# Output stores on ScalarE's DMA queue, and the order of transfers at the two joints of a convolution and Fourier-mixing kernel

### What is the reference?

```python
x = x + _L0_conv_ref(_gn(x), gamma, beta, W)      # group norm, batch norm, sign, binary 3x3 convolution
t = _to_tokens(x)                                 # 3136 tokens of 64 channels per image
t = t + _L1_attn_ref(_ln_t(t), k, v)
t = t + _L1_ffn_ref(_ln_t(t), sigma, phi, M_u, M_phi_plus, M_phi_minus, log_weights, gumbel)
# _L1_ffn_ref: causal convolution over the tokens with 16 spectral filters and 64x64 mixing
# matrices, and a short filter of 3 taps, for 4 sequence lengths, weighted:
Vf = jnp.fft.rfft(phi, n=4096, axis=0)
Uf = jnp.fft.rfft(u, n=4096, axis=1)
U  = jnp.fft.irfft(Vf[None, :, :, None] * Uf[:, :, None, :], n=4096, axis=1)[:, :sl]
out = jnp.einsum('btkd,k,kde->bte', U, s, M)
```

### What does the change do?

At the first joint the last two images' spectrum is stored in other pieces: rows 0 and 1 of each quarter first, then (behind the loads of rows 0 and 1 into `sa`) rows 2 and 3, then the rest. Before, row 0 alone was stored first, and the load of row 1 was issued after all of the rest had landed. SyncE now waits there only for rows 2 and 3, and for the rest in step 3, ahead of the loads of `res_ahead`. In step 0 TensorE and VectorE take the transform of row 1 behind the products of row 0 and the kernel units, where it stood ahead of them.

At the second joint two images of tokens are loaded ahead of the last rows' stores, where there were eight; two follow the last store, four come behind the loads of groups 1 and 2. Group 0 of `zv` is one load behind all stores of `zr`; it was twelve, of which eight were ahead of the last row's stores.

In stage 3 the output stores are issued by ScalarE, with loops of its own, and SyncE issues loads alone. `zr` is allocated as two tiles, and the tiles of stage 2 in another order.

```diff
+            prt = p2("prt", [P, C * B])
+            zr_even = p2("zr_even", [P, 2, B // 2, C])
+            res_ahead = p2("res_ahead", [P, 4, ROW])
             pr = p2("pr", [P, 2, C, F2])
-            res_ahead = p2("res_ahead", [P, 4, ROW])
-            zr = p2("zr", [P, 2, 2, B // 2, C])
-            prt = p2("prt", [P, C * B])
+            zr = (zr_even, p2("zr_odd", [P, 2, B // 2, C]))
...
             sp.wait_ge(spec_ready, 4 * B)
-            for first, n, stored in ((0, 1, spec_first), (1, VLO // 2 - 1, spec_stored[1]), (VLO // 2, VLO // 2, spec_stored[1])):
+            def store_last_spec(first, n, stored):
                 for q in range(4):
                     sp.dma_start(spec_dram[first:first + n, spec_rows(q), (B - 2) * C:B * C],
                                  spec_a[q * VLO + first:q * VLO + first + n, 1, :, :, :].rearrange("p r b d -> p r (b d)")).then_inc(stored, 16)
-                if first == 0:
-                    sp.wait_ge(spec_first, 64)
-                    sp.dma_start(sa[:, 0, (B - 2) * C:B * C], spec_dram[0, :, (B - 2) * C:B * C]).then_inc(sa_last, 16)
+            store_last_spec(0, 2, spec_first)
             for k in range(2):
                 sp.wait_ge(t2_stored[k], 16 * B // 2)
-                sp.wait_ge(spec_stored[k], 64 * (B // 4 + k))
+            load_dft_rv(0, 1)
+            sp.dma_start(sa[:, 1, 0:(B - 2) * C], spec_dram[1, :, 0:(B - 2) * C]).then_inc(sa_loaded[1], 16)
+            sp.wait_ge(spec_first, 64)
+            for k in range(2):
+                sp.dma_start(sa[:, k, (B - 2) * C:B * C], spec_dram[k, :, (B - 2) * C:B * C]).then_inc(sa_last[k], 16)
+            store_last_spec(2, 2, spec_second)
+            store_last_spec(4, VLO // 2 - 4, spec_stored[1])
+            store_last_spec(VLO // 2, VLO // 2, spec_stored[1])
+            sp.wait_ge(spec_second, 64)
...
-                    if live(j, k, behind) and not (part is load_sa and isinstance(j, int) and 4 * j + k == 0):
+                    if live(j, k, behind) and not (part is load_sa and isinstance(j, int) and 4 * j + k < 2):
...
                 if isinstance(j, int) and j == 0 and k == 3:
+                    sp.wait_ge(spec_stored[1], 64 * (B // 4 + 1))
                     for ahead in range(4):
                         sp.dma_start(res_ahead[0:A, ahead, :], t2_rows(8 + ahead)).then_inc(res_ahead_loaded, 16)
...
             for k in range(4):
                 step(VLO // 4, k)
-                if k < 2:
-                    sp.wait_ge(prod_done, 4 * (VLO - 2 + 2 * k))
-                    for image in range(4 * k, 4 * k + 4):
+                if k == 0:
+                    sp.wait_ge(prod_done, 4 * (VLO - 2))
+                    for image in range(2):
                         load_t2(0, image)
-                if k == 2:
-                    for slot in range(2):
-                        sp.wait_ge(zr_stored[slot], 128 * ((VLO - slot) // 2))
-                    load_first_group(0, VLO // 2)
-                    load_first_group(VLO // 2, VLO // 2 - 1)
-            sp.wait_ge(zr_stored[1], 128 * VLO // 2)
-            load_first_group(VLO - 1, 1)
+            for image in range(2, 4):
+                load_t2(0, image)
+            for slot in range(2):
+                sp.wait_ge(zr_stored[slot], 128 * VLO // 2)
...
             def load_group(j, g):
                 due(sp, v_inverse, 32 * j + 8 * g - 24)
-                if not (isinstance(j, int) and j == 0 and g == 0):
-                    sp.dma_start(zv[:, g, :, :, :].rearrange("p r b e -> p (r b e)"),
-                                 one(inv_dram, 4 * j + g).rearrange("o p r w -> (o p) (r w)")).then_inc(zv_loaded[g], 16)
+                sp.dma_start(zv[:, g, :, :, :].rearrange("p r b e -> p (r b e)"),
+                             one(inv_dram, 4 * j + g).rearrange("o p r w -> (o p) (r w)")).then_inc(zv_loaded[g], 16)
+                if isinstance(j, int) and j == 0 and g >= 1:
+                    if g == 1:
+                        sp.wait_ge(prod_done, 4 * VLO)
+                    for image in range(4 if g == 1 else 2 * g + 2, 2 * g + 4 if g < 3 else 8):
+                        load_t2(0, image)
...
-            for g in range(4):
-                load_group(0, g)
-            for g in range(2):
-                store_group(0, g)
-            for g in range(4):
-                load_group(1, g)
-                store_group(0 if g < 2 else 1, (g - 2) % 4)
+            for j in range(2):
+                for g in range(4):
+                    load_group(j, g)
             with sp.Fori(2, B // 8) as j:
                 for g in range(4):
                     load_group(j, g)
-                    store_group(j - 1 if g < 2 else j, (g - 2) % 4)
-            for g in range(2, 4):
-                store_group(B // 8 - 1, g)
...
# TensorE, and likewise copy_x on VectorE
             def step(j, k):
                 for h in range(2):
-                    if live(j, k, -1):
+                    if live(j, k, -1) and 4 * j + k > 0:
                         transform_r(*((j, k + 1) if k < 3 else (j + 1, 0)), h)
...
+                    if 4 * j + k == 0:
+                        transform_r(0, 1, h)
...
# ScalarE
+            def store_group(j, g):
+                for h in range(2):
+                    k = 2 * g + h
+                    act.wait_ge(summed, 32 * j + 4 * k + 4)
+                    act.dma_start(one(out_rows, 8 * j + k).rearrange("o a n -> (o a) n"), res(j, k)).then_inc(out_stored[k], 16)
+            for j in range(2):
+                for g in range(4):
+                    store_group(j, g)
+            with act.Fori(2, B // 8) as j:
+                for g in range(4):
+                    store_group(j, g)
```

More of the change, by code:

```diff
@@ L370, in build @@
         dft_rv_loaded = [sem(f"dft_rv_loaded{k}") for k in range(2)]
-        spec_first, sa_last = sem("spec_first"), sem("sa_last")
+        spec_first, spec_second, sa_last = sem("spec_first"), sem("spec_second"), [sem(f"sa_last{k}") for k in range(2)]
         idft_loaded = [sem(f"idft_loaded{k}") for k in range(4)]
@@ L564, in store_z @@
                         sp.dma_start(inv_dram[B // 4 * x:B // 4 * (x + 1), bass.ds(ri * V + s * VLO + v, 1), :, :].rearrange("n o r w -> r (n o) w"),
-                                     zr[q * R:(q + 1) * R, k % 2, s, :, :].rearrange("p b e -> p (b e)").rearrange("p (n w) -> p n w", w=2 * C)).then_inc(zr_stored[k % 2], 16)
+                                     zr[k % 2][q * R:(q + 1) * R, s, :, :].rearrange("p b e -> p (b e)").rearrange("p (n w) -> p n w", w=2 * C)).then_inc(zr_stored[k % 2], 16)
             def t2_rows(image):
                 return one(t2_dram, image).rearrange("o a n -> (o a) n")
[L570 to L575, removed]
             def load_t2(j, k):
@@ L836, in transform_r @@
                 due(pe, xd_ready, 4 * v + 2 * h)
-                if h == 1 and isinstance(j, int) and v == 0:
-                    pe.wait_ge(sa_last, 16)
+                if h == 1 and isinstance(j, int) and v < 2:
+                    pe.wait_ge(sa_last[v], 16)
                 for i in range(2):
@@ L938, in inverse_v @@
             def inverse_v(j, g):
-                pe.wait_ge(zv_loaded[g], 16 * j + (192 if g == 0 else 16))
+                pe.wait_ge(zv_loaded[g], 16 * j + 16)
                 for h in range(2):
@@ L1196, in step @@
             def step(j, k):
+                at_first = isinstance(j, int) and 4 * j + k == 0
                 for h in range(2):
-                    if live(j, k, -1):
+                    if live(j, k, -1) and not at_first:
                         copy_x(*((j, k + 1) if k < 3 else (j + 1, 0)), h)
@@ L1204, in step @@
                         copy_unit((k // 2 + 1) % 2, 4 * (k % 2) + 2 * h, UNITS + 16 * j + 4 * k + 2 * h, 4, (1,))
+                    if at_first:
+                        copy_x(0, 1, h)
             for n in early_dve[:4]:
@@ L1388, in copy_z @@
                     act.wait_ge(f2_done, 4 * v + 2 * e + s + 1)
-                    nc.scalar.copy(zr[:, (k + h) % 2, s, :, e * C // 2:(e + 1) * C // 2],
+                    nc.scalar.copy(zr[(k + h) % 2][:, s, :, e * C // 2:(e + 1) * C // 2],
                                    psum[:, 4 + s, :].rearrange("p (e b) -> p b e", b=B // 2)).then_inc(zr_ready, 1)
```

### What does the profiler show before the change?

One profiled execution on the slowest core, in us unless ns is written; L12 is line 12 of the kernel. 1 busy time (PEld: TensorE's weight loads), 2 busy tenths in 40 slices (PEclk: granted clock), 3 DMA queues, 4 the chain that ended last, 5 costly groups with the idle time before them and its releaser, 6 DMA issues.

```text
span 1314.6 us, 35441 instructions
## 1 busy us (share of the span) xinstructions
PE 1041.0 (79%) x14578; PEld 694.6 (53%) x14578; DVE 809.9 (62%) x1231; ACT 584.9 (44%) x906; POOL 273.0 (21%) x75
## 2 busy tenths in 40 slices
PE   1577689899999999855999999999999509755544
PEld 0554577677767777523566666666666203211111
DVE  4457878898989988643566666666666206433323
ACT  1036257777777777522555555555555300000000
POOL 1026125566566665610000000000000000000000
PEclk9797789999999999987999999999999759877667
DMA  9888634988888888665776767767675989999996
GB/s 212 210 214 199 198 98 121 240 206 228 219 219 234 221 218 222 156 125 165 187 185 157 170 169 170 180 159 172 164 174 129 249 147 376 347 320 325 310 296 247
DMA packets 176544, 274.07 MB, mean 208 GB/s; under 512 B 16808, under 2 KB 154424, under 8 KB 154744
## 3 DMA queue, kind: packets, MB, share of 16 engines
q1 hardware_dynamic: 175036, 269.81, 76.3%
q10 hardware_dynamic: 1394, 2.51, 0.6%
HBM read 152.07 MB, written 120.21 MB: 207 GB/s over the span
## 4 chain that ended last, share of the span: by engine, by line
PE 53%; DMA 29%; SPq 6%; ACT 5%; issue 4%; DVE 3%; ACTq 0%; DVEq 0%
PE psum L870 10%; PE psum L844 9%; PE psum L730 8%; DMA zv<-inv_r_store 8%; PE psum L788 7%; DMA shared<-in_x 7%; DMA t_store<-x 6%; PE psum L891 5%; PE psum L946 4%; PE psum L759 4%; PE psum L772 3%; DMA out_dram<-res_odd 3%; SPq L564 2%; ACT near L1318 2%; DMA out_dram<-res_ahead 2%
## 5 line engine op out<-in xcount | busy, mean ns | idle before, releaser
L946 PE MATMUL psum<-zv,idft_v_crop 128*98 128x512 f32 x256 | 140.2, 713 | 117.3 <-DMA zv<-inv_r_store 117.3
L1182 DVE STREAM_TRANSPOSE xd<-psum 128x512 f32<-128x512 f32 x256 | 160.8, 686 | 106.2 <-PE psum L844 106.2
L946 PEld LDWEIGHTS psum<-zv,idft_v_crop 128*98 128x98 f32 x256 | 50.0, 201 | 208.4 <-issue 163.1
L788 PE MATMUL psum<-bits,conv_same 128*128 128x196 bf16 x768 | 143.4, 254 | 10.3 <-ACT convc L1347 10.3
L844 PE MATMUL psum<-sa,dft_rv 64*32 64x512 f32 x2048 | 126.9, 602 | 24.3 <-DMA sa<-spec_a_store 24.3
L788 PE MATMUL psum<-near,conv_next 128*128 128x196 bf16 x768 | 143.1, 254 | 0.0
L759 PE MATMUL psum<-u,dft_a_crop 98*128 98x512 f32 x256 | 127.2, 623 | 18.2 <-ACT spec_a L1338 18.0
L1457 POOL TENSOR_TENSOR u<-x,mean 98x2048 f32<-98x2048 f32 x32 | 116.0, 3623 | 106.9 <-DVE mean L1156 106.9
L1447 POOL TENSOR_TENSOR u<-u,rstd 98x2048 f32<-98x2048 f32 x32 | 116.0, 3624 | 90.1 <-DVE rstd L1147 90.1
L730 PE MATMUL psum<-y_parts,x_parts 105*64 105x128 bf16 x4096 | 127.3, 220 | 1.0 <-issue 1.0
L1389 ACT COPY zr<-psum 128x512 f32<-128x512 f32 x128 | 68.8, 589 | 123.5 <-PE psum L891 113.1
(11 more groups left out here) (140 smaller groups left out, 1565.1 us busy)
## 6 DMA issues: line engine op xcount, KB each, us to landing
shared<-in_x SPq DMA_DIRECT2D x60, 784.0 KB
inv_r_store<-zr SPq DMA_DIRECT2D x256, 128.0 KB, 2.9
sa<-spec_a_store SPq DMA_DIRECT2D x31, 1024.0 KB, 6.1
spec_a_store<-spec_a SPq DMA_DIRECT2D x60, 512.0 KB, 9.2
zv<-inv_r_store SPq DMA_DIRECT2D x15, 2048.0 KB, 34.5
t_store<-x SPq DMA_DIRECT2D x32, 784.0 KB
res_odd<-t_store SPq DMA_DIRECT2D x16, 784.0 KB
out_dram<-res_odd SPq DMA_DIRECT2D x16, 784.0 KB
```

Of the source, the lines that this page charges most:

```text
L788: last = nc.tensor.matmul(psum[:, 2 + n % 2, g * TB // 2:(g + 1) * TB // 2].rearrange("p (q a) -> p q a", q=4), taps[:, ky, :], window(til ...
L946: nc.tensor.matmul(psum[0:A, m % 8, :], idft_v_crop[:, n, :], zv[:, g, 8 * n:8 * n + 8, h, :], start=True, stop=True).then_inc(v_inverse, 1)
L1182: last = nc.vector.transpose(xd[:, k % 2, s, :, i * B + 16 * h:i * B + 16 * h + 16, :].rearrange("p w b o -> p b w o"), psum[:, 2 * i + s, ...
```

### How long did it take before?

| quantity | value |
|---|---|
| time, median of 3 runs | 1325.23 us (1324.75 to 1327.68) |
| time of the profiled execution | 1316.39 us |
| its span in the trace | 1314.6 us |
| busy share of the span: PE, DVE, ACT, POOL | 79%, 62%, 44%, 21% |
| DMA, mean over the span | 274.07 MB, 208 GB/s |
| chain that ended last, by engine | PE 53%, DMA 29%, SyncE's DMA queue 6%, ACT 5% |
| mean granted TensorE clock | 0.906 of full speed |

### What happened to the run time?

| quantity | before | after |
|---|---|---|
| time, median of 4 runs | 1324.99 us | 1272.72 us |
| range of the runs | 1321.01 to 1327.68 us | 1270.71 to 1282.89 us |
| the profiled execution: time, span | 1316.39, 1314.6 us | 1282.89, 1281.1 us |
| stage 3: first matmul on `zv` to the end | 228.6 us | 228.1 us |
| stage 3: bytes moved, mean rate | 72.5 MB, 317 GB/s | 75.8 MB, 332 GB/s |

The account below looks back on a forecast made before the run. It took TensorE to be idle for transfers at both joints and stage 3 bound by the DMA engines, 93% busy at 325 GB/s. First joint 5, second 14, stores 4: 23 us, from 1325.2 to 1302 us, range 1287 to 1317.

Parts of the forecast that it names:

- The stores on a queue of their own: In stage 3: stores no longer hold SyncE's loads back; at most 7% of some 220 us, taken as 4 us.
- The second joint: Before stage 3: its first matmul comes near 1063 instead of 1085.95, 23 us earlier, of which some 14 stay.
- The four images pushed into stage 3: In stage 3: 3.1 MB still to be loaded there, 9 us at about 350 GB/s.
- The first joint: Rows 0 to 2: rows 0 and 1 are worked off in TensorE's wait, so row 2 starts some 5 us earlier.
- The prediction's rival: Stage 3: interleaved loads and stores cut 325 to about 290 GB/s, costing 27 us; 1331 us, chance of slower 0.08.

### Why was the prediction wrong: the stores' own queue was worth 26 us and not 4?

The forecast was 1302 us (1287 to 1317), 23 us less than before; the change took off 49.6 us by the ratio (medians: 1272.7 us against 1325.0). The direction was right. The size failed at one term. The terms, one by one:

**The stores on a queue of their own: forecast 4 us, in the traces 26 us. This is the main cause of the miss, and together with the second joint the main cause of the gain.** The prediction took the busy share of the DMA engines (93% at 325 GB/s) for a ceiling and allowed at most 7% of some 220 us, which is 15 us. That step failed: the share says how long packets were under way, not how fast they moved. Between 1120 and 1160 us of the traces, the changed kernel moved 379 GB/s at a share of 0.95, and the same kernel with its stores issued by SyncE 321 GB/s at 0.94. Over all of stage 3, four executions with SyncE's stores (the kernel before, each joint alone, both joints) moved 317, 296, 297 and 304 GB/s, and four with ScalarE's (the changed kernel, the stores alone, the changed kernel again, and with the old order) 332, 330, 342 and 354. At the means (303.5 and 339.5) the 75.8 MB take 249.8 and 223.3 us: 26.5 us less. A packet took less time too: with both joints new, 0.907 x 249.2 us x 16 engines over 8394 packets is 0.431 us with one queue, and 0.893 x 228.1 x 16 over 8389 is 0.388 us with two, of the same sizes. The median packet of 8 KB took 0.309 us with either; what differs is the mean, which for the 16 KB packets of the `zv` loads was 0.72 to 0.80 us with one queue and 0.68 to 0.70 with two. Taking the stores off ScalarE again left the kernel at 1315.7 us, 35 us above the changed kernel on the same chip (1280.6 us) and 43 us above its first measurement (1272.7 us).

It is the queue and not the program order. With the stores on ScalarE's queue but both issuing engines held to the old order, the kernel took 1271.4 us and stage 3 moved 354 GB/s, though SyncE spent over 120 us in waits for VectorE's sums. Nor did SyncE's issuing leave the engines without work: with one queue a load of a group took 1.30 us to issue in the median and with two 0.36, but the DMA engines were as busy with one as with two (share 0.907 and 0.893 over stage 3). The Trainium skill, "DMA: Bandwidth & Descriptors", section "Issuing engines are not separate DMA queues", says that issuing from several engines only saves the sequencer's time, usually small. This case measured more: 26 us of stage 3, also where the sequencers waited as before. The same page, section "Queues, rings and completion order", says that SyncE and ScalarE each own a ring on every DMA engine, and that an engine takes turns between rings packet by packet. The traces agree as far as they show both queues in work at once (60.2% and 29.1% of 16 engines over stage 3). No trace here shows in what order an engine took the packets, and why a packet gets shorter stays open.

**The second joint: forecast 23 us earlier, measured 26.** With two images of tokens loaded ahead of the last rows' stores in place of eight, and group 0 in one load behind them, issuing the last row's stores took 4.57 us in place of 15.72. From the inverse transform third from last to the first matmul of stage 3 the traces have 29.1 to 30.4 us instead of 54.8 to 55.7.

**The four images pushed into stage 3: forecast 9 us back, and 10.9 us by their bytes** (3.3 MB at 303.5 GB/s). The 10.9 us are an estimate from those two figures. With the second joint alone the kernel was 4 to 17 us faster (ratio 0.992), not 26, so a part of the 26 us did not reach the end.

**The first joint: forecast 5 us, measured 5.9, but by a misread row.** The prediction took the matmuls at 612.68 us for row 2. Each row has two such groups of 32, and 612.68 is the second half of row 1; row 2 began at 618.42. With the right row the lead at row 2 is 8.9 us, counted from row 0. The prediction had no term for what followed: rows 2 and 3 ran slower than before, so that at row 4 the lead was down to 5.9 us (67.6 to 68.7 us from row 0, against 73.9 to 74.3). Two errors cancelled, and that this term came out near 5 was luck.

**The sum.** 5.9 + 26 - 10.9 + 26.5 = 47.5 us, against 49.6 us measured (43 to 56). The parts run alone fit too: first joint 6 to 25 us, second joint 4 to 17, stores 18 with an interval from -1.5 to 37, both joints without the stores 5 to 25. These intervals are wide, since single executions of one kernel lay up to 48 us apart on that chip; the split rests on the traces, not on the times. Whether the queue is worth the same everywhere stays open: by medians it took off 15 us alone and 35 us on top of both joints, and stage 3 got shorter by 17 us (one trace against two) and by 31 us (three against two).

**The prediction's rival** had loads and stores in each other's way, stage 3 down to 290 GB/s and 1331 us (5 and 14 us off and 27 us on are 1333). The opposite happened: with two queues stage 3 moved 330 to 354 GB/s.

### What carries over to other kernels?

In this kernel a DMA share near 95% was no proof that the DMA limit is reached: compare the rate in the same row with the best rate the trace shows (here 426 GB/s while it mostly loaded), and where loads and stores share one queue, try a second queue before calling the stage bound. At a joint, issue what the next stage waits for ahead of bulk transfers that can come later, and charge those to the stage that takes them. Before a wait is priced by the next instruction of the same line, count how many groups one pass of the loop has.

### What did the runs show of the hardware that was not expected?

- Two queues, one with loads and one with stores, moved the same transfers at 330 to 354 GB/s; one queue with both moved them at 296 to 317 GB/s, at a DMA share of 0.89 to 0.92 over stage 3 in either case.
- In the changed kernel none of ScalarE's 32 stores took more than 0.35 us to issue, and SyncE's group loads took 0.36 us in the median; with both on SyncE's queue, in the kernel with both joints, the group loads took 1.30 us in the median and up to 3.80.
- Stage 3 varied between executions of kernels whose code is the same from the second joint on: 317 GB/s in the kernel before and 296 GB/s with the first joint alone. No experiment here says why.
